# Causal mask of the attention scores: from a matmul on TensorE into VectorE's row maximum

## The edit

The mask matmul goes. VectorE's row maximum becomes one tensor_tensor_reduce, which adds a bf16 mask (zeros, with the triangle in the last 128 columns) to the scores in PSUM, multiplies by -1, writes the result to the probabilities' tile in SBUF and gives the minimum, the negated row maximum. The exponential reads that tile, with scale -1, and writes it in place. The wait for a free probability tile moves from ScalarE to VectorE, and the scores of tile s wait for the maximum of tile s-2, not for its exponential. A small ternarising job on GpSimd now works in place, in two tiles instead of four, and a tile of ones lies elsewhere in SBUF.

```diff
         always = Memory(nc, first, last_byte)
         ident = always.take("ident", [P, P])
         ident_b = always.take("ident_b", [P, P], BF16)
-        mask_b = always.take("mask_b", [P, P], BF16)
         half = always.take("half", [P, NT])
-        ones = always.take("ones", [P, P])
         acc = always.take("acc", [P, NT, D])
         stats = always.take("stats", [P, NT, 6])
         mv = always.take("mv", [P, NT, 2])
...
         xmv = m.take("xmv", [P, 2])
         xrow = m.take("xrow", [P, 8])
         thr_now = m.take("thr_now", [P, 2, 1])
+        mask = m.take("mask", [P, CH + P], BF16)
         raw1_place = m.next
         raw1 = m.take("raw1", [P, D])
         below1 = m.take("below1", [P, D], BF16)
-        above1 = m.take("above1", [P, D], BF16)
-        tern1_tile = m.take("tern1_tile", [P, D], BF16)
+        m.take("tables_rest", [P, 192])
         late = m.next
         pT = [[m.take(f"pT{c}{n}", [P, 4 * (c + 1), CH], F32R) for n in "hl"] for c in range(2)]
         pT1_place, zT_place = late + 4 * CH * 4 * 2, m.next
...
             n = (i + 1) * P
             return t[:, 0:n] if n <= CH else t[:, 0:n].rearrange("p (b n) -> p b n", b=2)
 
+        def mask_view(i):
+            n = (i + 1) * P
+            if n <= CH:
+                return mask[:, CH + P - n:]
+            whole, v = mask[:], mask[:, CH - n // 2:]
+            return bass.AP(v.tensor, v.offset, [list(whole.ap[0]), [P, 2], [1, n // 2]])
+
         def chunk(t, c):
             return t[:, c * CH:(c + 1) * CH]
 
...
 
             def store_tern1(t):
                 sp.wait_ge(tern1_done, t + 1)
-                sp.dma_start(tern_dram.ap()[:, bass.ds(t, 1), :], tern1_tile[:].rearrange("p (a d) -> p a d", a=1)).then_inc(tern1_out, 16)
+                sp.dma_start(tern_dram.ap()[:, bass.ds(t, 1), :], below1[:].rearrange("p (a d) -> p a d", a=1)).then_inc(tern1_out, 16)
 
             for c in range(NCH):
                 tiles = slice(c * NT // NCH, (c + 1) * NT // NCH)
...
                         nc.gpsimd.tensor_copy(thr_now[:], thr_l1[:, :, bass.ds(u, 1)]).then_inc(tern1_step, 1)
                         pool.wait_ge(tern1_step, 3 * u + 1)
                         pool.sem_inc(pool_waits, 1)
-                        nc.gpsimd.tensor_scalar(above1[:], raw1[:], thr_now[:, 0, 0:1], None, ALU.is_gt).then_inc(tern1_step, 1)
+                        pool.wait_ge(tern1_out, 16 * u)
+                        pool.sem_inc(pool_waits, 1)
                         nc.gpsimd.tensor_scalar(below1[:], raw1[:], thr_now[:, 1, 0:1], None, ALU.is_lt).then_inc(tern1_step, 1)
+                        nc.gpsimd.tensor_scalar(raw1[:], raw1[:], thr_now[:, 0, 0:1], None, ALU.is_gt).then_inc(tern1_step, 1)
                         pool.wait_ge(tern1_step, 3 * u + 3)
-                        pool.wait_ge(tern1_out, 16 * u)
-                        nc.gpsimd.tensor_tensor(tern1_tile[:], below1[:], above1[:], ALU.subtract).then_inc(tern1_done, 1)
+                        pool.sem_inc(pool_waits, 1)
+                        nc.gpsimd.tensor_tensor(below1[:], below1[:], raw1[:], ALU.subtract).then_inc(tern1_done, 1)
                     if isinstance(u, int) and s == NT + 2:
                         tables()
 
...
 
             def exp(u, s):
                 act.wait_ge(max_done, 2 * NT * u + s + 1)
-                if s >= 4:
-
-                    act.wait_ge(t_ready, NTG * u + TG[s - 3])
-                nc.scalar.activation(prob_view(prob[s % 4], TILE[s]), score_view(sc[s % 2], TILE[s]), ACT.Exp,
+                nc.scalar.activation(prob_view(prob[s % 4], TILE[s]), prob_view(prob[s % 4], TILE[s]), ACT.Exp, scale=-1.0,
                                      bias=nmax[:, s % 4:s % 4 + 1], accum_out=rsum[:, s % 4:s % 4 + 1]).then_inc(exp_done, 1)
 
             def high_p(u, s):
...
             def row_max(u, s):
                 dve.wait_ge(s_ready, 2 * NT * u + s + 1)
                 i = TILE[s]
-                nc.vector.tensor_reduce(nmax[:, s % 4:s % 4 + 1], score_view(sc[s % 2], i), AX.X if i < 4 else AX.XY,
-                                        ALU.max, negate=True).then_inc(max_done, 1)
+                dve.sem_inc(dve_waits, 1)
+                if s >= 4:
+                    dve.wait_ge(t_ready, NTG * u + TG[s - 3])
+                    dve.sem_inc(dve_waits, 1)
+                nc.vector.tensor_tensor_reduce(prob_view(prob[s % 4], i), score_view(sc[s % 2], i), mask_view(i), -1.0, 3e38,
+                                               ALU.add, ALU.min, nmax[:, s % 4:s % 4 + 1]).then_inc(max_done, 1)
 
             def recip(u, s):
                 dve.wait_ge(exp_done, 2 * NT * u + s + 1)
...
                     pe.wait_ge(g_lo, r.read("K11"))
                 if s >= 2:
 
-                    pe.wait_ge(exp_done, 2 * NT * u + s - 1)
+                    pe.wait_ge(max_done, 2 * NT * u + s - 1)
                 ql, w = [v[:, i * P:(i + 1) * P] for v in qT[a]], widths(i)
                 for b, k0, wd in w:
                     mm(sc[s % 2][:, b, 0:wd], ql[0], kT[a][0][:, k0:k0 + wd], start=True, stop=False)
                     mm(sc[s % 2][:, b, 0:wd], ql[0], kT[a][1][:, k0:k0 + wd], start=False, stop=False)
-                b, k0, wd = w[-1]
-                mm(sc[s % 2][:, b, i * P - k0:i * P - k0 + P], ident_b[:], mask_b[:], start=False, stop=False)
                 for b, k0, wd in w:
                     last = mm(sc[s % 2][:, b, 0:wd], ql[1], kT[a][0][:, k0:k0 + wd], start=False, stop=True)
                 last.then_inc(s_ready, 1)
```

More of the change, by code:

```diff
@@ L178, in transformer_kernel @@
         above_fc = m0.take("above_fc", [P, 2 * F], BF16)
+        ones = m0.take("ones", [P, P])
         m0 = Memory(nc, zero_at[1][1], zero_at[2][0])
@@ L662, in _ @@
                                          pattern=[[-1, P]], channel_multiplier=1))
-            link(nc.gpsimd.memset(mask_b[:], 0.0))
-            link(nc.gpsimd.affine_select(out=mask_b[:], in_=mask_b[:], compare_op=ALU.is_ge, fill=-1e10, base=0,
+            link(nc.gpsimd.memset(mask[:], 0.0))
+            link(nc.gpsimd.affine_select(out=mask[:, CH:], in_=mask[:, CH:], compare_op=ALU.is_ge, fill=-1e10, base=0,
                                          pattern=[[-1, P]], channel_multiplier=1))
```

## The program it belongs to

```python
k = jnp.einsum('ihd,bpd->biph', W_K, x)
q = jnp.einsum('ihd,bpd->biph', W_Q, x)
v = jnp.einsum('ihd,bpd->biph', W_V, x)
scores = jnp.einsum('biph,biqh->biqp', k, q)
mask = jnp.tril(jnp.ones((pos, pos), dtype=x.dtype))
masked = scores * mask - jnp.float32(10000000000.0) * (1.0 - mask)
attn = jax.nn.softmax(masked / jnp.sqrt(jnp.float32(d_head)), axis=-1)
z = jnp.einsum('biqp,biph->biqh', attn, v)
```

## The kernel as it stood

| | before |
|---|---|
| time, median of 3 runs | 727.43 us (727.24 to 728.15) |
| the profiled execution | 727.26 us, its span 725.5 us |
| TensorE, matmuls | 682.6 us busy (94%) |
| VectorE | 523.3 us busy (72%) |
| ScalarE | 379.9 us busy (52%) |
| GpSimd | 196.8 us busy (27%) |
| row maxima on VectorE, 128 | 96.6 us busy, 53.8 us of idle time before them |
| exponentials on ScalarE, 128 | 95.4 us busy, 85.8 us of idle time before them |
| chain of waits that ended last | TensorE 83%, VectorE 10%, ScalarE 3% |
| granted TensorE clock, mean | 0.988 |

### Profiler output for the unedited kernel

How to read it: one execution, slowest core, us unless ns; L and a number is a source line. 1 busy time by engine, 2 the same in 40 slices (tenths; PEclk the granted TensorE clock), 3 DMA queues, 4 the chain that set the end, 5 groups by cost and what they waited for, 6 DMA issues and landing times.

```text
span 725.5 us, 13873 instructions
## 1 busy us (share of the span) xinstructions
PE 682.6 (94%) x4418; PEld 601.2 (83%) x4418; DVE 523.3 (72%) x1164; ACT 379.9 (52%) x832; POOL 196.8 (27%) x305
## 2 busy tenths in 40 slices
PE   3699999999999999999999999999999878999997
PEld 2478888878888888888888878888888857999997
DVE  5776778667876777676778667876777889675774
ACT  3545646563765466455646563765466754232322
POOL 2323202310331133023202310331134184142313
PEclk9889999999999999999999999999999999999999
DMA  8400200010001001000100020000004109757330
GB/s 289 159 1 16 63 1 0 14 61 0 14 7 54 0 14 31 30 0 14 61 0 0 14 61 0 14 13 19 1 14 122 48 0 176 156 159 135 52 60 21
DMA packets 40253, 34.49 MB, mean 48 GB/s; under 512 B 4994, under 2 KB 39074, under 8 KB 39970
## 3 DMA queue, kind: packets, MB, share of 16 engines
q1 hardware_dynamic: 40226, 34.15, 18.3%
HBM read 24.18 MB, written 9.96 MB: 47 GB/s over the span
## 4 chain that ended last, share of the span: by engine, by line
PE 83%; DVE 10%; ACT 3%; issue 2%; POOL 1%; DMA 0%; DVEq 0%; ACTq 0%
PE gp L1437 11%; PE gp L1439 11%; PE gp L1438 11%; PE tp L1443 9%; PE sc L1492 6%; PE sc L1487 5%; PE sc L1488 5%; PE sc L1776 3%; PE gp L1443 3%; PE tp L1437 3%; PE tp L1439 2%; PE tp L1438 2%; PE tp L1561 2%; PE sc L1490 1%; PE gp L1551 1%
## 5 line engine op out<-in xcount | busy, mean ns | idle before, releaser
L695 POOL TENSOR_SCALAR prob<-prob,rinv 128x1024 f32<-128x1024 f32 (+7 forms) x128 | 95.9, 751 | 207.2 <-DVE rinv L1134 207.2
L856 ACT ACTIVATE prob<-sc,nmax 128x1024 f32<-128x1024 f32 (+7 forms) x128 | 95.4, 745 | 85.8 <-DVE nmax L1129 85.7
L1129 DVE TENSOR_REDUCE nmax<-sc 128x1 f32<-128x1024 f32 (+7 forms) x128 | 96.6, 755 | 53.8 <-PE sc L1492 52.7
L1443 PE MATMUL tp<-ident,prob 128*128 128x128 f32 x576 | 83.4, 274 | 4.1 <-DVE pT1l L1142 3.4
L1443 PEld LDWEIGHTS tp<-ident,prob 128*128 128x128 f32 x576 | 68.0, 141 | 12.7 <-DVE pT1l L1142 5.4
L865 ACT ACTIVATE pT1h<-tp 128x512 fp32r<-128x512 f32 (+3 forms) x128 | 59.4, 517 | 26.6 <-PE tp L1443 26.6
L1142 DVE TENSOR_TENSOR pT1l<-tp,pT1h 128x512 fp32r<-128x512 f32 (+3 forms) x128 | 69.2, 583 | 2.8 <-ACT pT1h L865 2.4
L1437 PE MATMUL gp<-pT1h,vh 128*128 128x512 f32 (+2 forms) x128 | 50.0, 390 | 0.7
L865 ACT ACTIVATE pT0h<-tp 128x512 fp32r<-128x512 f32 (+1 forms) x64 | 27.4, 439 | 41.2 <-PE tp L1443 40.9
L1439 PE MATMUL gp<-pT1h,vl 128*128 128x512 f32 (+2 forms) x128 | 46.0, 359 | 0.0
L1438 PE MATMUL gp<-pT1l,vh 128*128 128x512 f32 (+2 forms) x128 | 46.0, 359 | 0.0
(11 more groups left out here) (510 smaller groups left out, 2060.4 us busy)
## 6 DMA issues: line engine op xcount, KB each, us to landing
qk_scratch<-stagh SPq DMA_DIRECT2D x16, 256.0 KB, 3.1
st_q<-qk_scratch SPq DMA_DIRECT2D x16, 192.0 KB, 4.7
st_k<-qk_scratch SPq DMA_DIRECT2D x16, 192.0 KB, 5.3
raw_q<-in_L_attn_W_Q_dram SPq DMA_DIRECT2D x8, 256.0 KB, 2.7
raw_k<-in_L_attn_W_K_dram SPq DMA_DIRECT2D x8, 256.0 KB, 2.7
raw_v<-in_L_attn_W_V_dram SPq DMA_DIRECT2D x8, 256.0 KB, 3.1
raw_q<-in_L_attn_W_O_dram SPq DMA_DIRECT2D x8, 256.0 KB, 2.5
qk_scratch<-stagl SPq DMA_DIRECT2D x8, 256.0 KB, 3.3
```

The lines of the kernel that those rows point to most:

```text
L695: nc.gpsimd.tensor_scalar(prob[s % 4][:, 0:w], prob[s % 4][:, 0:w], rinv[:, s % 4:s % 4 + 1], 1.0, ALU.mult, ALU.mult).then_inc(pn_done, 1)
L856: nc.scalar.activation(prob_view(prob[s % 4], TILE[s]), score_view(sc[s % 2], TILE[s]), ACT.Exp, bias=nmax[:, s % 4:s % 4 + 1], accum_out= ...
L1129: nc.vector.tensor_reduce(nmax[:, s % 4:s % 4 + 1], score_view(sc[s % 2], i), AX.X if i < 4 else AX.XY, ALU.max, negate=True).then_inc(max ...
L1443: last = nc.tensor.transpose(g[:, k * P:(k + 1) * P], b, idn)
```

## Measured

Change in run time: -0.54%.

The changed kernel takes 724.1 us, median of 5 runs (722.84 to 724.59), against 727.71 us (727.24 to 728.77) of the kernel before: ratio 0.9946, 95% interval 0.9931 to 0.996. It is faster by 3.6 us; 13.4 were forecast, and the time lies above the range, which went from 709.5 to 721 us.

The account below looks back on a forecast made before the run. The prediction took TensorE to set the time in the eight attention rounds: 727.4 - 15.4 for the mask matmuls + 2 for longer waits on transpose banks = 714 us, range 709.5 to 721 us in 8 cases of 10.

Parts of the forecast that it names:

- What the matmul costs: On TensorE in the attention rounds: each mask matmul costs 0.12 us, though its record shows 0.23; times 128 tiles, 15.4 us.
- all on the path: TensorE in the eight attention rounds: the mask matmuls' whole 15.4 us comes off the time, giving 712 us if nothing else moves.
- already fulfilled: The wait for the probabilities' tile, moved to VectorE: already fulfilled in TensorE's order; no cost was put on it.
- 2 us in all for VectorE's delays: VectorE, steps 3 to 8 of a round: hardly rests, so TensorE waits longer for transpose banks, 2 us over eight rounds.
- The fused operation's rate: VectorE's row maximum: adding the mask and writing to SBUF free in rate; 683 ns two-operand pass against 682 ns plain maximum.
- The rival of half rate: VectorE's fused operation at half rate, its 97 us double: about 744 us, the strongest way to slower; slower had chance 0.12.
- The read-out of the minimum: VectorE: a separate small instruction writes out the minimum, nearest row the 153 ns reciprocal, up to 20 us more busy time.
- The score banks, free at the maximum: TensorE's score matmuls: releasing their banks at the maximum, not the exponential, is worth nothing by itself, as none waits.

## Looking back

### Why the prediction was wrong

The main cause: of the 15.4 us that the mask matmul takes on TensorE, only 10.5 could be gained, and the rest of the change gave 6.7 of them back, 4.9 through waits and semaphore instructions that now stand ahead of VectorE's row maximum. With the matmul taken out alone (the causal mask is then left out of the computation) the kernel is 10.5 us faster. With a mask matmul of zeros put back into the changed kernel, so that everything but the removal is kept, it is 6.7 us slower than the kernel before. 10.5 - 6.7 = 3.8 us, and 3.6 were measured. That this sum comes out so well is in part luck: by rounds of the profiled executions, 1.44 us gained and 0.81 lost would leave 0.63, and 0.48 were found.

- **What the matmul costs.** The prediction read 0.12 us per tile from the starts. That was right: with the matmul out alone, 12 of the 16 steps of a round (a step goes from the start of one score tile to the start of the next, counted from 0) became 0.11 to 0.14 us shorter. What it made of that, "all on the path", failed: in the four others (4, 8 and the last two) TensorE gained nothing. In step 8 TensorE's next product needs the values that VectorE has evicted, and the chain from the scores' end over maximum, exponential and the two evictions of the values to that product is 2.18 us with the matmul and without it. In the last step TensorE's wait for a transpose bank grew by about what the matmul had cost, from 0.38 to 0.52 us; steps 4 and 14 were not followed. So the term was mis-sized: 1.44 us per round and not 1.92, in eight rounds 11.5 us of 15.4. The kernel's time shows 10.5; in its profiled execution 1.2 us went after the attention rounds, where TensorE's granted clock averaged 0.57 over 8 us and, in the kernel before, over 4 us.
- **The wait for a free probability tile, "already fulfilled".** It was, and it still cost time; this is where the prediction's mechanism failed. The prediction put the price of the waits at nothing. The diff gives each of the maximum's two waits, for the scores and for the tile, a semaphore instruction of its own, and the maximum then starts 0.30 us after the last score matmul where it started at 0.04. These two pairs put into the kernel before, with nothing else, cost 4.9 us (732.19 for 727.26 us). The fulfilled wait put ahead of the late one, so that only one instruction stands behind the scores, gives 2.8 us back in the changed kernel (721.28 us).
- **Why so small a delay reaches the end.** The prediction looked at TensorE's waits, 5.1 us in 455, and at VectorE's 54 us of idle time before the maxima, and allowed 2 us in all for VectorE's delays; the rest of the change cost 6.7. A short wait doesn't mean slack: before, the product of step 8 started 0.15 us after the end of the subtraction it needs, with no wait in the profile, and after the change, with a wait of 0.33 us in the profile, it again starts 0.15 us after it. So it had no slack, and the delay ahead of it went through. Nor is idle time of VectorE slack where it lies inside such a chain: in step 8 of the kernel before VectorE is idle for 0.86 us before the maximum and for 0.94 us before the subtraction of the values. In the four steps with the loss (2, 4, 8 and 13) the change makes a round 0.66 us longer, and they should have been 0.48 shorter.
- **The fused operation's rate.** Right: 682 ns for 512 elements, with the addition and the write to SBUF. The rival of half rate did not occur. The read-out of the minimum is a separate instruction, as forecast, with 83 ns and not 153 in the records, and behind a maximum of 512 elements the reciprocal starts 0.61 us after the maximum's start with it and 0.60 without it.
- **The score banks, free at the maximum.** Forecast to be worth nothing by itself. No matmul of the scores shows a wait before or after, which agrees, but the release was not tried alone.
- **The exponential from SBUF.** Not in the prediction. It takes 780 for 745 ns in the mean. Together with 0.04 us that the fused maximum starts later than a plain one behind the same waits, it stands in the 1.8 us (6.7 - 4.9) that the waits don't explain; how these 1.8 us divide was read from one step of the trace and not tried. The Trainium skill, page "VectorE: DVE Perf Modes", section "The TRN2 errata", gives ScalarE 52 cycles more per instruction from SBUF than from PSUM at 1.2 GHz; an estimate from that is 43 ns. The trace has 34 ns at 1024 elements, less than the page, and the measurement decides.

The busy times couldn't show the cause: VectorE's went from 523.3 to 525.4 us. The Trainium skill, page "Perfetto Trace Analysis", section "Per-instruction lifecycle", says that the time an instruction spends waiting for semaphores falls outside its profiled window. The trace agrees: the maximum's record of 512 elements has 682 ns before and after, and only its start moved, by 0.26 us.

### What to carry to other kernels

Count the waits and semaphore instructions that an edit puts between a late result and the instruction that consumes it: a fulfilled wait is cheaper ahead of the late one (2.8 us here). When work is taken off the busiest engine, follow each chain that leaves it and returns, and measure its slack from the last producer's end to the consumer's start; a wait of zero in the profile can be a slack of zero. The price of a removed instruction is then the distance of the starts times only the steps in which nothing else ends last.

### What the runs showed of the hardware

- On VectorE a semaphore instruction behind a late wait, and a second, fulfilled wait with its own, each delay the start by 0.11 us: the plain maximum starts 0.04 us after the scores with neither, 0.15 with the first and 0.26 with both; the fused one 0.19 with the first and 0.30 with both, and it was not run with neither. How a pair's 0.11 us divides between wait and semaphore instruction was not tried. Where VectorE was busy until then, the maximum followed the instruction before it as closely as before the change.
- A bf16 matmul of 128 columns between float32r matmuls has a record of 0.23 us, starts 0.04 us before the next matmul, and costs 0.12 us.
- TensorE's waits are partly hidden in the records. These are the first matmuls of the key projection in step 2, in the timeline of the kernel before:

```profile
319.08 0.39 PE L1437 MATMUL gp<-xnTh,wT_kh 128*128 128x512 f32 x1
319.31 0.40 PE L1438 MATMUL gp<-xnTl,wT_kh 128*128 128x512 f32 x1
```

And in that of the changed kernel:

```profile
317.37 0.50 PE L1446 MATMUL gp<-xnTh,wT_kh 128*128 128x512 f32 x1
317.71 0.40 PE L1447 MATMUL gp<-xnTl,wT_kh 128*128 128x512 f32 x1
```

  No idle time stands there, but the record is 0.50 us long and not 0.39, and the starts are 0.34 us apart and not 0.23.
- The granted clock around the start of the first round differed between the profiled executions. Windows of 36 to 40 and 40 to 45 us (span, then busy us and count of TensorE, its weight loads, VectorE, ScalarE and GpSimd, then the clock), before:

```profile
36.00:40.00 4.00, 3.46 (x20) 2.55 (x19) 3.06 (x7) 1.33 (x2) 0.11 (x1) 0.50 0.01 4
40.00:45.00 5.00, 5.00 (x25) 3.96 (x24) 1.90 (x4) 1.49 (x3) 1.10 (x5) 0.74 0.00 0
```

After:

```profile
36.00:40.00 4.00, 3.45 (x17) 2.42 (x15) 2.90 (x7) 0.70 (x1) 0.58 (x3) 0.50 0.01 4
40.00:45.00 5.00, 5.00 (x21) 4.59 (x20) 1.91 (x5) 1.73 (x3) 0.94 (x3) 0.55 0.01 2
```

  The clock is at its lower level (0.50, 1.2 GHz) from 36 to 40 us in both and rises to the upper one (1.00, 2.4 GHz) between 40 and 45 us, later in the execution of the changed kernel. There the first round took 69.58 us before and 70.29 after, though each later one was 0.48 shorter: about 1.2 us lost, of which 0.6 came back because that round began earlier (38.43 for 39.07 us). This isn't shown to be an effect of the change: with a mask matmul put back and the rest of the change kept, the first round was 1.5 us longer than a later one, in the kernel before 1.7, with the matmul taken out alone 1.9, in the changed kernel 2.9, with its two waits in the other order 2.9, with the waits added alone 2.7. An estimate from these: the clock alone can move the time of one execution by about 1 us.
